# Passing the transposed context from the memory attention to the head attention through DRAM

### Which function is being tuned?

```python
def _L0_xattn_ref(x, W_qkv, W_o, ..., K_mem, V_mem, clip_k):    # the memory attention
    Q = (x @ W_qkv.T)[..., :D]
    scores = coef * jnp.einsum('bsd,bnd->bsn', Q, K_mem)
    scores = scores - jnp.max(scores, axis=-1, keepdims=True)
    thr = jax.lax.top_k(scores, clip_k)[0][..., -1:]
    scores = jnp.where(scores < thr, -jnp.inf, scores)
    att = jax.nn.softmax(scores, axis=-1)
    return jnp.einsum('bsn,bnd->bsd', att, V_mem) @ W_o.T

def _L1_xattn_ref(x, cond, mask, wq, bq, wk, bk, wv, bv, wo, bo):    # the head attention, 16 heads of 16
    q = _w8a8_linear(x, wq, bq).reshape(B, N, H, D).transpose(0, 2, 1, 3)
    k = (cond @ wk.T + bk).reshape(B, L, H, D).transpose(0, 2, 1, 3)
    v = (cond @ wv.T + bv).reshape(B, L, H, D).transpose(0, 2, 1, 3)
    scores = jnp.einsum('bhnd,bhld->bhnl', q, k) * inv_sqrt_d + mask[:, None]
    attn = jax.nn.softmax(scores, axis=-1)
    o = jnp.einsum('bhnl,bhld->bhnd', attn, v).transpose(0, 2, 1, 3).reshape(B, N, C)
    return _w8a8_linear(o, wo, bo)

x = x + _L0_xattn_ref(_layernorm(x), ..., ctx_2048, ctx_2048, 54)
x = x + _L0_ffn_ref(_layernorm(x), ...)
x = x + _L1_xattn_ref(_layernorm(x), ctx_2048, mask_BxSxS2_ff0, ...)
x = x + _L1_ffn_ref(_layernorm(x), ...)
```

### What does the change do?

The memory attention stores each batch's CT to a DRAM tensor; ScalarE waits for that store before it overwrites CT. The mask loads go out one batch later in the program of the DMA queue. The head attention has no context tile and no `turn` slots: it loads CT from DRAM into one of two tiles. The side slots of `keys` and `values` stand at other units: keys at 1, 3, 5, 7, 9, 11 (before 4, 6, 8, 10, 12, 13), values at 15, 17, 19, 21, 23, 24 (before 14, 16, 18, 20, 22, 24).

```diff
@@ memory_attention, sync
+            def store_turned(b):
+                for r in range(2):
+                    sp.wait_ge(tr_free[r], (b + 1) * (TT // 2) + 1)
+                sp.dma_start(ct_dram[b], CT[:]).then_inc(ct_out, 16)
...
                 for u in range(CS):
                     b = i * CS + u
+                    store_turned(b - 2)
                     sp.wait_ge(pv_full, b - (CS - 1))
                     load(b, u)
-                    sp.wait_ge(m_seen, b - 1)
-                    load_mask(b, u)
+                    sp.wait_ge(m_seen, b - 2)
+                    load_mask(b - 1, u + 1)
@@ memory_attention, scalar
-            def copy_context(b):
+            def copy_context(b, first=False):
+                if not first:
+                    act.wait_ge(ct_out, 16 * b)
@@ head_attention
-    C = g.sb("hctx", [P, CHUNKS, D])
-    CT = g.sb("hctxT", [P, KC, LP])
+    CT = [g.sb(f"hctxT{u}", [P, KC, LP]) for u in range(2)]
...
-    for n, x in enumerate(TURN):
-        SIDES[n // 2].append(x)
...
-    for x, v in zip(KEYS, (4, 6, 8, 10, 12, 13)):
+    for x, v in zip(KEYS, (1, 3, 5, 7, 9, 11)):
         SIDES[v].insert(0, x)
...
-        SIDES[CHUNKS + 2 * s + 2].append(x)
-    START = TURN + KEYS + VALS
+        SIDES[min(CHUNKS + 2 * s + 3, UNITS)].append(x)
+    START = KEYS + VALS
@@ head_attention, sync
+            def load_turned(b, u, first=False):
+                if not first:
+                    sp.wait_ge(c_in, 16 * b)
+                sp.dma_start(CT[u][:, :, 0:L], ct_dram[b]).then_inc(c_in, 16)
...
+            def valued(order, base):
+
+                filled(sp, base, order.index(VALS[-1]))
+                stand_alone(sp, g.passed)
...
-                    turned(FRONT, base_of(b + 1))
-                    load_ctx(b + 3)
+                    valued(FRONT, base_of(b))
+                    load_turned(b + 3, 1 - u)
@@ head_attention, tensor
-                if kind == "turn":
+                if kind == "keys":
                     if s == 0:
-                        pe.wait_ge(c_in, (f + ahead + 1) * 32)
-                    for j in (2 * s, 2 * s + 1):
-                        for k in range(KC):
-                            c = k * D + (j % 2) * P
-                            last = pe.transpose(r[:, c:c + P], C[:, j, k * P:(k + 1) * P], t["ident"][:])
@@ head_attention, scalar
-                if kind == "turn":
-                    act.activation(CT[:, :, s * D:(s + 1) * D], r[:].rearrange("p (k c) -> p k c", k=KC),
-                                   ACT.Copy).then_inc(free[i % RING], 1)
@@ build
+        ct_dram = nc.dram_tensor("context_turned", (B, P, KC, L), F32).ap()
```

More of the change, by code:

```diff
@@ L356, in load_context, with memory_attention @@
     eng.dma_start(tile[0:REST, RUN, :], ctx[b, RUN * P:L, :]).then_inc(sem, 16)
-def memory_attention(g, t, w):
+def memory_attention(g, t, w, ct_dram):
     nc = g.nc
@@ L399, in memory_attention @@
     y_full, y_done = g.sem("y_full"), g.sem("y_done")
+    ct_out = g.sem("ct_out")
     cand_done, short_ready, short_full = g.sem("cand_done"), g.sem("short_ready"), g.sem("short_full")
@@ L411, in load_mask @@
                 sp.dma_start(mt[u % 2][:], mask[b]).then_inc(m_in[u % 2], 16)
+            def store_turned(b):
+                for r in range(2):
+                    sp.wait_ge(tr_free[r], (b + 1) * (TT // 2) + 1)
+                sp.dma_start(ct_dram[b], CT[:]).then_inc(ct_out, 16)
             for u in range(CS):
                 load(u, u)
-                if u >= 2:
-                    sp.wait_ge(m_seen, u - 1)
-                load_mask(u, u)
+                if u < 2:
+                    load_mask(u, u)
+            store_turned(0)
+            store_turned(1)
+            sp.wait_ge(m_seen, 1)
+            load_mask(2, 0)
             with sp.Fori(1, B // CS) as i:
@@ L420, in _ @@
                     b = i * CS + u
+                    store_turned(b - 2)
                     sp.wait_ge(pv_full, b - (CS - 1))
                     load(b, u)
-                    sp.wait_ge(m_seen, b - 1)
-                    load_mask(b, u)
+                    sp.wait_ge(m_seen, b - 2)
+                    load_mask(b - 1, u + 1)
+            store_turned(B - 2)
+            sp.wait_ge(m_seen, B - 2)
+            load_mask(B - 1, 1)
+            store_turned(B - 1)
+            sp.wait_ge(ct_out, 16 * B)
         @block.gpsimd
@@ L572, in turn @@
                 look(b, i, u)
-            copy_context(0)
+            copy_context(0, True)
             copy_scores(0, 0)
@@ L996, in _, with head_attention @@
                 copy_stack(B - 2 + u, PAIRS - 1, u)
-def head_attention(g, t, w, q_dram, x_dram, y_dram):
+def head_attention(g, t, w, ct_dram, q_dram, x_dram, y_dram):
     nc = g.nc
     PAIRS = B // 2
-    ctx, mask = w["ctx_2048"], w["mask_BxSxS2_ff0"]
+    mask = w["mask_BxSxS2_ff0"]
     HH = H // 2
@@ L1042, in head_attention @@
     fr = [g.ps(f"front{r}", [P, BANK]) for r in range(RING)]
-    CONSTS = 11
+    CONSTS = 12
     TS = CHUNKS // 2
@@ L1052, in head_attention @@
     MAX_UNIT = CHUNKS
-    TURN = [("turn", s, 1) for s in range(TS)]
     KEYS = [("keys", s, 1) for s in range(len(KB))]
@@ L1119, in _ @@
         def _(sp):
-            def load_ctx(b):
-                load_context(sp, C, ctx, b, c_in)
+            def load_turned(b, u, first=False):
+                if not first:
+                    sp.wait_ge(c_in, 16 * b)
+                sp.dma_start(CT[u][:, :, 0:L], ct_dram[b]).then_inc(c_in, 16)
             def load_rows(b, u, f):
@@ L1180, in program @@
             def program(masked):
-                sp.wait_ge(consts, 1)
-                load_ctx(0)
+                load_turned(0, 0, True)
                 load_mask(0, 0, masked)
@@ L1185, in program @@
                     load_rows(0, 0, f)
-                turned(START, 0)
-                load_ctx(1)
+                load_turned(1, 1)
                 for k in range(KC):
                     stack_keys(0, 0, k)
-                turned(FRONT, base_of(0))
-                load_ctx(2)
+                valued(START, 0)
+                load_turned(2, 0)
                 load_rows(1, 1, 0)
@@ L1226, in slot @@
                     return
-                if kind == "turn":
+                if kind == "keys":
                     if s == 0:
-                        pe.wait_ge(c_in, (f + ahead + 1) * 32)
-                    for j in (2 * s, 2 * s + 1):
-                        for k in range(KC):
-                            c = k * D + (j % 2) * P
-                            last = pe.transpose(r[:, c:c + P], C[:, j, k * P:(k + 1) * P], t["ident"][:])
[L1234 to L1238, removed]
+                        pe.wait_ge(c_in, (f + ahead + 1) * 16)
                     k, n = KB[s]
@@ L1241, in slot @@
                     for kk in range(KC):
-                        last = pe.matmul(r[:, 0:m], t["wkT"][:, kk, k * P:(k + 1) * P], CT[:, kk, c:c + m],
+                        last = pe.matmul(r[:, 0:m], t["wkT"][:, kk, k * P:(k + 1) * P], CT[1 - u if ahead else u][:, kk, c:c + m],
                                          start=(kk == 0), stop=(kk == KC - 1))
@@ L1246, in slot @@
                         for kk in range(KC):
-                            last = pe.matmul(r[:, (j % 2) * D:(j % 2 + 1) * D], CT[:, kk, j * P:(j + 1) * P], t["wvT"][:, kk, :],
+                            last = pe.matmul(r[:, (j % 2) * D:(j % 2 + 1) * D], CT[1 - u if ahead else u][:, kk, j * P:(j + 1) * P], t["wvT"][:, kk, :],
                                              start=(kk == 0), stop=(kk == KC - 1))
@@ L1346, in program @@
             def program(masked):
+                pe.wait_ge(consts, 2)
                 for i in range(len(START)):
@@ L1381, in slot @@
                     return
-                if kind == "turn":
-                    act.activation(CT[:, :, s * D:(s + 1) * D], r[:].rearrange("p (k c) -> p k c", k=KC),
-                                   ACT.Copy).then_inc(free[i % RING], 1)
-                elif kind == "keys":
+                if kind == "keys":
                     if s % len(BLOCKS) == 0 and order is not START:
@@ L1454, in _ @@
             n = 0
-            for part, value in ((C[:, RUN, :], 0.0), *((V[u][:, RUN, :, SUMCOL:VW], 0.0) for u in range(2)),
+            for part, value in (*((CT[u][:, :, L:LP], 0.0) for u in range(2)), *((V[u][:, RUN, :, SUMCOL:VW], 0.0) for u in range(2)),
                                 *((V[u][:, 0:RUN, :, SUMCOL:VW], 1.0) for u in range(2)),
@@ L1782, in build @@
                 scope(memory_queries)
-                scope(memory_attention, w)
+                scope(memory_attention, w, ct_dram)
                 g.at = first
@@ L1797, in build @@
             g.at = stack
-        scope(head_attention, w, q_dram, x_dram, y_dram)
+        scope(head_attention, w, ct_dram, q_dram, x_dram, y_dram)
         with ExitStack() as last:
```

### What does the profiler show before the change?

One profiled execution on the slowest core, in us unless ns is written; L12 is line 12 of the kernel. 1 busy time (PEld: TensorE's weight loads), 2 busy tenths in 40 slices (PEclk: granted clock), 3 DMA queues, 4 the chain that ended last, 5 costly groups with the idle time before them and its releaser, 6 DMA issues. The chain is left out here.

```text
span 3583.6 us, 84190 instructions
## 1 busy us (share of the span) xinstructions
PE 3081.3 (86%) x30125; PEld 2097.4 (59%) x30125; DVE 2009.6 (56%) x5742; ACT 1745.2 (49%) x2765; POOL 615.2 (17%) x661
## 2 busy tenths in 40 slices
PE   4788689967999763799999999999999999999627
PEld 3566466644666542466666666666666666666414
DVE  3677877741111394355656565656565656565366
ACT  2444344422122153365656565656565656565437
POOL 0000000000000015332323132323231323232000
PEclk7999899958999855999999999999999999999769
DMA  2333232301000031555555455555554555454211
GB/s 59 131 115 107 77 114 92 99 0 50 0 0 0 18 89 60 113 119 102 119 102 119 100 118 102 118 100 118 101 119 99 119 101 118 100 118 86 54 44 37
DMA packets 108362, 308.03 MB, mean 86 GB/s; under 512 B 32182, under 2 KB 64962, under 8 KB 96834
## 3 DMA queue, kind: packets, MB, share of 16 engines
q1 hardware_dynamic: 108098, 303.96, 36.3%
HBM read 142.22 MB, written 19.66 MB: 45 GB/s over the span
## 5 line engine op out<-in xcount | busy, mean ns | idle before, releaser
L1497 DVE TENSOR_REDUCE block_max<-front 100x1 f32<-100x512 f32 (+1 forms) x1536 | 939.8, 653 | 794.7 <-PE front L1259 794.0
L1415 ACT ACTIVATE probs<-hs 128x800 f32<-128x800 f32 (+1 forms) x768 | 618.9, 835 | 102.5 <-PE hs L1295 100.6
L1259 PE MATMUL front<-k_stack,hq_stack 96*100 96x512 bf16 (+1 forms) x1536 | 518.9, 381 | 39.3 <-DMA k_stack<-k_stack 21.2
L1295 PEld LDWEIGHTS hs<-hq_stack,k_stack 99*128 99x128 bf16 x6144 | 360.4, 99 | 120.4 <-issue 32.0
L1474 POOL TENSOR_TENSOR k_rest<-k_rest,k_parts 128x512 f32<-128x512 f32 (+1 forms) x192 | 211.1, 1100 | 1273.7 <-ACT k_parts L1396 1266.9
L1295 PE MATMUL hs<-hq_stack,k_stack 99*128 99x100 bf16 x6144 | 405.4, 208 | 23.4 <-issue 17.4
L1247 PE MATMUL front<-wvT,hctxT 128*128 128x256 f32 x1536 | 382.0, 392 | 4.3 <-ACT k_rest L1394 3.3
L1242 PE MATMUL front<-hctxT,wkT 128*128 128x512 f32 (+1 forms) x768 | 353.9, 584 | 2.0 <-ACT hctxT L1383 0.8
L1311 PE MATMUL hacc<-probs,values 128*17 128x100 f32 x12288 | 347.9, 251 | 6.8 <-ACT probs L1415 6.1
L1311 PEld LDWEIGHTS hacc<-probs,values 128*17 128x17 f32 x12288 | 248.0, 97 | 155.6 <-issue 131.0
L1400 ACT ACTIVATE values<-front 128x512 f32<-128x512 f32 x192 | 114.6, 597 | 419.1 <-PE front L1247 419.1
(11 more groups left out here) (268 smaller groups left out, 3710.2 us busy)
## 6 DMA issues: line engine op xcount, KB each, us to landing
k_stack<-k_parts SPq DMA_DIRECT2D x1536, 45.1 KB, 2.1
k_stack<-k_stack SPq DMA_DIRECT2D x64, 722.0 KB, 5.5
ctx<-in_ctx_dram SPq DMA_DIRECT2D x32, 1408.0 KB
hctx<-in_ctx_dram SPq DMA_DIRECT2D x32, 1408.0 KB
k_stack<-k_stack SPq DMA_DIRECT2D x64, 361.0 KB, 8.5
mask<-in_mask_BxSxS_ff_dram SPq DMA_DIRECT2D x32, 564.1 KB
q_stacks<-q_stackT SPq DMA_DIRECT2D x32, 300.0 KB, 2.6
hq_stack<-q_stacks SPq DMA_DIRECT2D x64, 150.0 KB, 2.4
```

The costliest lines, as they stand in the source:

```text
L1259: last = pe.matmul(r[0:S, 0:m], QS[u][0:STACK, h, :], KS[u][0:STACK, h, c:c + m], start=True, stop=not masked)
L1295: last = pe.matmul(dst, KSF[u][:, c:c + P], QS[u][:, f * HH + h, :], start=True, stop=not masked)
L1415: act.activation(pr[v % PRS][0:WIDTH[j], :, :], sc[v % 2][0:WIDTH[j], :, 0:HQ * S], ACT.Exp).then_inc(e_done, 1)
L1497: dve.tensor_reduce(bmax[:, h, n:n + 1], r[0:S, 0:BLOCKS[n][1]], AX.X, ALU.max).then_inc(free[i % RING], 1)
```

### How fast was the old version?

| | |
|---|---|
| median time | 3582.72 us |
| profiled execution: its own time, its span | 3585.41 us, 3583.6 us |
| granted TensorE clock, mean | 0.92 |
| TensorE matmul busy | 3081.3 us (86%) |
| VectorE / ScalarE / GpSimd busy | 2009.6 / 1745.2 / 615.2 us |
| transposes of the context in the head attention | 768, from 1399.6 to 3256.7 us |

### Faster or slower?

Run time went up by 0.83%.

The changed kernel takes 3608.58 us (median of 5 runs, 3598.53 to 3627.31) against 3582.72 us before. The ratio is 1.0083, with a 95% interval of 1.0047 to 1.0118: 26 us slower, clear of the noise, where 113 us less were forecast.

What follows compares the result with a forecast made beforehand. The prediction took the head attention to be bound by TensorE. 3583 us less 110 (transposes), less 15 (keys and values places), plus 15 (store) gave 3470 us, 8 in 10 between 3405 and 3530.

Steps and rivals of the forecast that it cites:

- putting keys and values at odd units: Head attention: keys and values on the units without the double values step give 15 us.
- The share of TensorE's time that I had argued from: Head attention: a batch takes about 60 us and TensorE hardly idles; VectorE and ScalarE, busy five to seven tenths, have room.
- The evening out of TensorE's work between even and odd units: Head attention: the new places for keys and values even TensorE's work out against the maxima on VectorE, 15 us.
- The transposes: Head attention: removing 768 transposes, 123 us of TensorE's busy time, brings 100 to 120 us back; 110 in the sum.
- a tenth to a fifth that no row gave: Head attention: share of the transposes' time not paid for today, because matmuls of neighbouring groups overlap.
- The store: Memory attention: 1.48 MB stored per batch takes 11 us, mostly fits, costs 0.5 us a batch, 15 us in all.
- The strongest way to end slower: Memory attention: store lands behind loads, 32 batches each wait 6 us or more; about 3700 us; chance of slower 0.06.
- a head stage that gives back only 80 us: Head attention, part of the way to about 3700 us: the stage becomes limited by the maxima, returning only 80 us.

### Why was the prediction wrong?

**The step that failed: that putting keys and values at odd units gives something back.** The products of `keys` and `values` (projections of the context, side work of TensorE between the heads' scores) went to odd units, because the weighing with the values runs on even ones, and I had credited that with 15 us. It costs 87 us: with the places alone put back, the changed kernel took 3521.9 us instead of 3608.6. From the other side, with places nearly like the new ones as its only change, the kernel before took 3669.5 us instead of 3581.9. That is the main cause of the measured outcome: without it the change is a gain of 60 us, with it a loss of 26.

**What the odd units do.** The new list takes keys from units 12 and 13 to 9 and 11, and values from 14 to 15. Units 12 to 14 are then left with maxima, short products whose largest entries VectorE reads out of a ring of three PSUM banks, and after unit 12 VectorE runs a chain of five small steps on the maxima of half the heads, in which it empties no bank. The 1.6 to 2 us products were what TensorE did meanwhile. Without them it fills the three banks and stops, 1.56 to 1.59 us in every batch; over the batches that is about 50 us. Moving all keys one step later, at odd units still, put a product back there: 3553.6 us, about 55 of the 87 us. Moving only the last keys slot to unit 13 gave 35: it closed that pause, but opened one of 0.9 us in unit 11, where VectorE is busy with the output of an earlier batch. The share of TensorE's time that I had argued from hid this: it was busy nearly all the time because the schedule put long products beside VectorE's chain, not because TensorE alone set the pace everywhere. The other 32 us stay with the odd units and their cause is open: with keys one step later units 4 to 11 take 0.92 us a batch more than with the old places, for keys products of the same total length, and moving the one slot that waited right behind a keys product changed nothing (3550.9 us). The evening out of TensorE's work between even and odd units gained nothing by itself either: where a pair of units holds the same work, as units 17 and 18 after and 16 and 17 before, their median times add to 4.48 and 4.52 us.

**The transposes: mechanism right, size too large.** Removing them was to give 110 us, from 123 us of busy time less a tenth to a fifth that no row gave; with the old places and the store's cost counted, they gave 67. In the batches that start no turn of the loop (a turn is two batches) the units with transposes became 2.77 us shorter, which would be 86 us over 31 batches; so 24 of the 43 us that are missing were never to be had there. In the batches that start a turn they became only 1.21 us shorter, and that is the rest. TensorE used to make transposes after one pause of about 2 us; without them it pauses a second time in most turns, 0.9 to 1.5 us, and goes on at the lower clock. Time at 1.2 GHz in the head attention (1600 to 3300 us) grew from 20 us before to 92 us with the old places; by an estimate from half the clock, up to 36 us of that difference are lost. That the second pause comes because the transposes no longer stand there is argued from the traces; no run put a substitute in their place.

**The store: right in kind.** I charged 15 us and let a store take 11 us. The store alone cost 7 us; in the changed kernel ScalarE waits only for the first store, 10.2 us. No later store was waited for: one lands in 5.5 us. The traffic of a batch was 3.5 MB and not 3.4, and it passed in the same 20 us. The strongest way to end slower that I named, 6 us of wait in every batch, did not happen. What I had put beside it, a head stage that gives back only 80 us, came near with 67, but the kernel ended slower by a way that I had not considered.

**The chain's slow steps.** Some steps of VectorE's chain run slow, at moments when GpSimd splits keys beside it. In the change max_rest takes 0.87 us where it takes 0.17 undisturbed. The Trainium skill's page "SBUF — State Buffer" (section "SBUF: two separate sides") says that GpSimd and VectorE share one pair of ports, and that a GpSimd instruction or a VectorE instruction with two SBUF inputs, whichever starts first, holds the pair for its whole length. The trace agrees: max_rest has two SBUF inputs, it began 0.14 us after GpSimd's 0.98 us split and ended 0.03 us after it. The change did not bring this. In the kernel before, the two casts of the chain are the slow ones:

```profile
2267.00 0.77 DVE L1509 CAST max_parts<-neg_max 100x8 bf16<-100x8 f32 x1
2268.00 0.54 DVE L1511 CAST max_parts<-max_rest 100x8 bf16<-100x8 f32 x1
```

From its first step to the end of its last, that chain takes 1.88 us in the median before, 1.71 in the change, 1.90 in the kernel before with keys and values moved, and 1.00 where nothing disturbs it, as with the last keys slot at unit 13. Before, TensorE had a product to run beside a chain of 1.88 us and did not stop. So the missing product is what the change brought; but the 0.7 to 0.9 us that GpSimd adds are in the chain in both kernels with the long pause, and no run had the product missing beside an undisturbed chain. How much of the 1.56 us they make is open.

**The clock.** The pause beside the chain has a lower clock behind it. In the kernel before with keys and values moved, time at 1.2 GHz grew from 20 to 65 us, nearly all of it in units 14 and 15; by an estimate from half the clock that is up to 22 of its 88 us. In the change the total is 96 us, 92 with the old places: there the low clock moved and hardly grew.

### What carries over to other kernels?

A side product in an interleaved schedule is also cover for another engine's chain. Before moving it, list what each engine does at the place that it leaves, and count the banks that stand between them: here new places for keys and values, which took the products of under 2 us from beside a chain of under 2 us, cost 87 us, more than the 67 us that removing 24 transposes a batch had gained. Look for every stretch in which the other engine empties no bank, not only the longest: moving one product back beside the chain uncovered the next one. And a change that both removes work and moves work is best read as two changes; each alone takes one edit to build, and here they had opposite signs.

### What did the runs show of the hardware?

A store of 1444 KB (1.48 MB) to DRAM landed in 5.5 us, and the load of the same bytes in the head attention, beside many small copies between SBUF tiles, in 12.3 us. The memory attention carried 3.5 MB in a 20 us batch, up to 203 GB/s in a slice, with no change in its pace. TensorE paused for 1.4 to 2.4 us at each turn of the loop, mostly with nothing to wait for that the profile shows. With the transposes behind that pause gone, a second one of 0.9 to 1.5 us followed in 10 of 12 turns, and the time at the lower clock grew from 20 to 92 us. A pause of 1.75 us in the middle of a batch had the same companion, 65 us at the lower clock in place of 20. Five small steps of VectorE took 1.00 us alone and 1.7 to 2.1 us with GpSimd at work beside them, each slow step ending 0.03 us after an instruction of GpSimd.
